# A graph network on one core: whole-array score products, sums ahead of transposes, packed feature sets in pooling

## The edit

Attention: the queries are copied into a tile with one more axis, in which the other half of the partitions is zero, so a product of all 128 rows with 128 columns takes the place of two of 64 rows with 64 columns; ScalarE makes 16 copies of queries in a batch instead of 8. TensorE's sums of b-2 are put ahead of the transposes of b+1. The small product of edge types is moved from the start of the node update to the end of the attention. Pooling: the products with ones take all four tiles of a batch at once, 2 in a batch instead of 8. The rows of features, 260 numbers each, lie densely in the `kv` tile in 8 sets instead of 6 with a stride of 512, and the small buffers (SETS, FEW) go from 6 and 3 to 8 and 4 (PSETS, PFEW). The renaming in the rest of pooling is left out below.

```diff
+PSETS = 8
+PFEW = 4
...
-        q = s("q", (P, FEW, BT, H, W))
+        q = s("q", (P, FEW, BT, 2, H, W))
...
                     for u in range(BT):
-                        act.activation(q[:, k % FEW, u, :, 0:WL], qT[:, :, bass.ds(rows[u], WL)], ACT.Copy).then_inc(m.q_ready, 1)
-                        act.activation(q[:, k % FEW, u, :, WL:W], qT[:, :, bass.ds(rows[BT + u], WH)], ACT.Copy).then_inc(m.q_ready, 1)
+                        for e in range(2):
+                            half = slice(e * DH, (e + 1) * DH)
+                            act.activation(q[half, k % FEW, u, e, :, 0:WL], qT[half, :, bass.ds(rows[u], WL)], ACT.Copy).then_inc(m.q_ready, 1)
+                            act.activation(q[half, k % FEW, u, e, :, WL:W], qT[half, :, bass.ds(rows[BT + u], WH)], ACT.Copy).then_inc(m.q_ready, 1)
...
+                for e in range(2):
+                    v.memset(q[(1 - e) * DH:(2 - e) * DH, :, :, e, :, :], 0.0).then_inc(m.q_clear, 1)
...
                         for i in range(2):
-                            for e in range(2):
-                                rows = slice(e * DH, (e + 1) * DH)
-                                last = pe.matmul(sc_ps[:, k % 2, e, i, u * HW:(u + 1) * HW], kT[rows, u, i, :],
-                                                 q[rows, k % FEW, u, :, :].rearrange("p h w -> p (h w)"),
-                                                 start=False, stop=u == BT - 1 and i == 1)
+                            last = pe.matmul(sc_ps[:, k % 2, i, :, u * HW:(u + 1) * HW], kT[:, u, i, :],
+                                             q[:, k % FEW, u, :, :, :].rearrange("p e h w -> p e (h w)"),
+                                             start=False, stop=u == BT - 1)
...
                 def step(b, n, k):
                     scores(b, n, k)
+                    if after(b, 2):
+                        sums(b - 2, None, (k - 2) % SETS)
                     if not isinstance(b, int) or b + 1 < BATCHES:
                         transposes(b + 1, n + 1 if k == SETS - 1 else n, (k + 1) % SETS)
-                    if after(b, 2):
-                        sums(b - 2, None, (k - 2) % SETS)
...
+                for h in range(H):
+                    last = pe.matmul(kT_ps[0:3, 0, :, :].rearrange("p i n -> p (i n)"), ee[:, h, :], wo[0:DH, h, :], start=h == 0, stop=h == H - 1)
+                last.then_inc(m.ew_ready, 1)
...
-    feat = g["kv"][:, :, :, 0:FROW]
+    feat = g["kv"][:, :, :, :].rearrange("p a b c -> p (a b c)")[:, 0:PSETS * BT * FROW].rearrange("p (a b c) -> p a b c", b=BT, c=FROW)
...
-                    if b >= SETS:
-                        pool.wait_ge(m.sums_ready, b - SETS + 1)
+                    if b >= PSETS:
+                        pool.wait_ge(m.sums_ready, b - PSETS + 1)
...
-                        for e in range(2):
-                            last = pe.matmul(out_ps[e * DH:(e + 1) * DH, k % 2, u * HW + 2 * W:(u + 1) * HW], ones_f[:, :],
-                                             wgt[:, k % 2, u, :, :].rearrange("p (a e) w -> p e a w", e=2)[:, e, :, :], start=True, stop=True)
+                    for e in range(2):
+                        last = pe.matmul(out_ps[e * DH:(e + 1) * DH, k % 2, 0:BT * HW].rearrange("p (u x) -> p u x", x=HW)[:, :, 2 * W:HW], ones_f[:, :],
+                                         wgt[:, k % 2, :, :, :].rearrange("p u (a e) w -> p e (u a) w", e=2)[:, e, :, :], start=True, stop=True)
```

More of the change, by code:

```diff
@@ L182, in build @@
                 a_placed = sb("a_placed", (3, NP_, H), BF16, src_st)
-                loaded = [nc.alloc_semaphore(f"feat_loaded{k}") for k in range(SETS)]
+                loaded = [nc.alloc_semaphore(f"feat_loaded{k}") for k in range(PSETS)]
                 features(nc, t, sb, pb, locals())
@@ L1116, in attention_edges @@
         out_ps = pb(st, "out_ps", (P, 2, 512))
-        with phase(nc, "ae", "turn", "q_ready", "sel_ready", "kT_ready", "kT_copied",
+        with phase(nc, "ae", "turn", "q_clear", "q_ready", "sel_ready", "kT_ready", "kT_copied",
                    "scores_ready", "own_ready", "top_ready", "low_ready", "exp_ready", "z_ready", "rz_ready",
-                   "att_ready", "weights_ready", "sums_ready", "added", "weights_loaded", ends=(loaded,)) as (block, m):
+                   "att_ready", "weights_ready", "sums_ready", "added", "weights_loaded", "ew_ready", ends=(loaded,)) as (block, m):
             @block.sync
@@ L1123, in _ @@
                 one = bass.ds(layer, 1)
-                wo, gam, bet, bo, ee, types, _, _ = update_parts(qT)
-                sp.wait_ge(m.q_ready, BATCHES * ROW)
+                wo, gam, bet, bo, ee, _, types, _, _ = update_parts(qT)
+                sp.wait_ge(m.q_ready, BATCHES * 2 * ROW)
                 sp.dma_start(ee[:, :, :], t["Ee"][one].rearrange("a p h n -> p (a h) n")).then_inc(m.weights_loaded, 16)
@@ L1249, in _ @@
                         add(b, b % SETS, rows, n)
+                _, _, _, bo, _, ew, _, _, _ = update_parts(qT)
+                v.wait_ge(m.ew_ready, 1)
+                v.tensor_tensor(ew, kT_ps[0:3, 0, :, :].rearrange("p i n -> p (i n)"), bo, ALU.add)
             @block.tensor
@@ L1263, in scores @@
                         pe.wait_ge(m.own_ready, b - 1)
-                    for e in range(2):
[L1265 to L1268, removed]
+                    for i in range(2):
+                        for e in range(2):
+                            pe.matmul(sc_ps[:, k % 2, i, e, :], ident_big[:, :], bc(marks[:, bass.ds(b * BT, BT), :], 2, H),
+                                      start=e == 0, stop=False)
+                    pe.wait_ge(m.q_ready, b * (2 * ROW) + 2 * ROW)
                     for u in range(BT):
@@ L1304, in _ @@
                     sums(b, None, b % SETS)
+                wo, _, _, _, ee, _, _, _, _ = update_parts(qT)
+                pe.wait_ge(m.weights_loaded, 96)
+                for h in range(H):
+                    last = pe.matmul(kT_ps[0:3, 0, :, :].rearrange("p i n -> p (i n)"), ee[:, h, :], wo[0:DH, h, :], start=h == 0, stop=h == H - 1)
+                last.then_inc(m.ew_ready, 1)
 def node_update(nc, t, sb, pb, g):
     hid, eps, totals = g["hid"], g["eps"], g["totals"]
-    wo, gam, bet, bo, ee, types, y, yn = update_parts(g["qT"])
+    wo, gam, bet, _, _, ew, types, y, yn = update_parts(g["qT"])
     with ExitStack() as st:
@@ L1313, in s @@
             return sb("nu_" + name, shape, dt, st)
-        ew = s("ew", (3, D))
         stats, mv, std, rstd = ln_buffers(s)
-        ew_ps, prod = pb(st, "ew_ps", (P, 512)), pb(st, "nu_prod", (P, 3, 512))
-        with phase(nc, "nu", "ew_ready", "ew_done", "hid_back", "used", "added+dve", "turn",
+        prod = pb(st, "nu_prod", (P, 3, 512))
+        with phase(nc, "nu", "hid_back", "used", "added+dve", "turn",
                    "ln_step", "std_ready", "scaled", "shifted", "done+act") as (block, m):
@@ L1324, in _ @@
             def _(pe):
[L1325 to L1328, removed]
                 for c in range(CHUNKS):
@@ L1335, in _ @@
                             pe.matmul(o, totals[:, h, nodes], wo[:, h, :], start=h == 0, stop=False)
-                        pe.matmul(o, types[:, nodes], ew[:, :], start=False, stop=True).then_inc(m.used, 1)
+                        pe.matmul(o, types[:, nodes], ew, start=False, stop=True).then_inc(m.used, 1)
             @block.gpsimd
@@ L1866, in s @@
             return sb("pe_" + name, shape, dt, st)
-        a_src = s("a_src", (3, FEW, BT, H, W), BF16)
+        a_src = s("a_src", (3, PFEW, BT, H, W), BF16)
         ones, ones_f = s("ones", (3, P), BF16), s("ones_f", (P, DH))
         awe, ab = s("awe", (P, H)), s("ab", (P, H))
-        sel = s("sel", (P, FEW, BT, W), BF16)
-        edge = s("edge", (P, FEW, BT, H))
+        sel = s("sel", (P, PFEW, BT, W), BF16)
+        edge = s("edge", (P, PFEW, BT, H))
         own = s("own", (P, 2, BT, H))
@@ L1901, in select @@
                 def select(b, k):
-                    if after(b, FEW):
-                        act.wait_ge(m.weights_ready, b - FEW + 1)
+                    if after(b, PFEW):
+                        act.wait_ge(m.weights_ready, b - PFEW + 1)
                         act.sem_inc(m.turn, 1)
-                    act.activation(sel[:, k % FEW, :, :], marks[:, bass.ds(b * BT, BT), 0:W], ACT.Copy, bias=1.0, scale=-1.0).then_inc(m.sel_ready, 1)
+                    act.activation(sel[:, k % PFEW, :, :], marks[:, bass.ds(b * BT, BT), 0:W], ACT.Copy, bias=1.0, scale=-1.0).then_inc(m.sel_ready, 1)
                 def sources(b, k):
                     rows = tile_rows(nc, mybir.EngineType.Activation, tile_row, b)
-                    if after(b, FEW):
-                        act.wait_ge(m.scores_ready, b - FEW + 1)
+                    if after(b, PFEW):
+                        act.wait_ge(m.scores_ready, b - PFEW + 1)
                     for u in range(BT):
                         for e in range(2):
```

(30 more changed lines are left out.)

22 lines of the change are left out of this document (11 added, 11 removed).

## The program it belongs to

```python
def _message_passing(h, src, tgt, et, Wq, bq, Wk, bk, Wv, bv, Ee, Wo, bo, n_nodes):
    Q = (h @ Wq.T + bq).reshape(-1, H, DH)
    K = (h @ Wk.T + bk).reshape(-1, H, DH)
    V = (h @ Wv.T + bv).reshape(-1, H, DH)
    scores = jnp.einsum('ehd,egd->ehg', Q[src], K[tgt]) / jnp.sqrt(jnp.float32(DH))
    attn = jax.nn.softmax(scores, axis=-1)
    msg = jnp.einsum('ehg,egd->ehd', attn, V[tgt]).reshape(-1, HID)
    msg = msg + Ee[et]
    proj = msg @ Wo.T + bo
    return jax.ops.segment_sum(proj, src, num_segments=n_nodes)
```

```python
score = a_s[:, src] + a_d[:, dst] + aw_e[:, None] * elem[None, :] + ab[:, None]
w = jnp.exp(-jax.nn.relu(score / 20.0))
dst_f = feats[:, dst]
seg = lambda vals: jax.ops.segment_sum(vals, src, num_segments=N)
pooled = jax.vmap(lambda wi, fi: seg(wi[:, None] * fi))(w, dst_f)
row_sum = jax.vmap(lambda wi: seg(wi))(w)
out = pooled / row_sum[:, :, None]
```

## The kernel as it stood

| | before |
|---|---|
| time, median of 3 runs | 4945.29 us (4937.62 to 4949.57) |
| the profiled execution | 4938.27 us, span 4936.4 us |
| TensorE products (PE) busy | 3502.0 us (71%), 36105 records |
| TensorE weight loads (PEld) busy | 2732.3 us (55%) |
| VectorE (DVE) busy | 2735.4 us (55%) |
| ScalarE (ACT) busy | 1428.3 us (29%) |
| GpSimd (POOL) busy | 2421.1 us (49%) |
| 2000 to 2250 us (attention): PE, DVE, ACT, POOL busy | 198.05, 156.66, 94.35, 144.72 us; granted clock 0.94 |
| 4250 to 4500 us (pooling): PE, DVE, ACT, POOL busy | 154.58, 114.69, 59.77, 164.87 us; granted clock 0.50 |

### One profiled run, no edit

The page is one execution under the profiler, slowest core; times in us unless marked ns, Lnnn a source line. Parts: engine busy times, 40 slices in busy tenths (PEclk is TensorE's granted clock), DMA queues, the critical chain, the costliest instruction groups (busy, mean ns, idle before and its releaser), DMA issues. The chain is left out here.

```text
span 4936.4 us, 110710 instructions
## 1 busy us (share of the span) xinstructions
PE 3502.0 (71%) x36105; PEld 2732.3 (55%) x36105; DVE 2735.4 (55%) x8902; ACT 1428.3 (29%) x5904; POOL 2421.1 (49%) x2373
## 2 busy tenths in 40 slices
PE   4666553777887787788777887777785646666677
PEld 3444331466676646666664566666563535555666
DVE  7666666466666545666665466666542434444523
ACT  0222220333333214333331333333222212222132
POOL 2666566455555325555551555555203566666201
PEclk9555555899889898999998999999877755555589
DMA  1110003455555314555551455555215633333000
GB/s 60 44 39 27 1 1 82 137 152 151 147 148 150 98 70 138 153 150 149 150 143 36 132 150 151 152 149 150 64 33 167 125 82 86 86 86 86 27 27 21
DMA packets 209056, 493.69 MB, mean 100 GB/s; under 512 B 73145, under 2 KB 97301, under 8 KB 207880
## 3 DMA queue, kind: packets, MB, share of 16 engines
q0 software_dynamic: 149120, 429.71, 31.2%
q1 hardware_dynamic: 59799, 62.33, 4.1%
HBM read 430.59 MB, written 62.94 MB: 100 GB/s over the span
## 5 line engine op out<-in xcount | busy, mean ns | idle before, releaser
L1142 POOL DMA_INDIRECT kv<-kv_table,slot_dst x1200 | 1218.6, 1016 | 920.3 <-PE out_ps L1288 619.9
L1288 PE MATMUL out_ps<-hid,kv 128*64 128x64 f32 x9984 | 544.9, 238 | 437.9 <-issue 405.2
L1288 PEld LDWEIGHTS out_ps<-hid,kv 128*64 128x64 f32 x9984 | 425.8, 147 | 584.1 <-issue 540.8
L1209 DVE TENSOR_REDUCE ae_own<-sc_ps 128x64 f32<-128x1024 f32 x312 | 382.1, 1225 | 629.2 <-DMA nodes_placed<-rows,node_pos 576.8
L1275 PE MATMUL sc_ps<-ae_q,ae_kT 64*128 64x64 f32 x9984 | 683.2, 291 | 19.5 <-ACT ae_kT L1151 19.5
L1275 PEld LDWEIGHTS sc_ps<-ae_q,ae_kT 64*128 64x128 f32 x9984 | 638.6, 203 | 92.5 <-ACT ae_kT L1151 47.8
L741 POOL DMA_INDIRECT edge_records<-rec_c,idx x416 | 423.2, 1017 | 348.3 <-ACT rec_c L501 225.2
L1193 DVE TENSOR_TENSOR totals<-totals,out_ps 128x32 f32 x2496 | 447.5, 179 | 209.9 <-DVE totals L1193 4.1
L1151 ACT ACTIVATE ae_kT<-kT_ps 128x512 f32<-128x512 f32 x624 | 340.3, 594 | 703.8 <-remote 591.7
L1890 POOL DMA_INDIRECT kv<-feature_table,slot_dst x412 | 421.1, 1022 | 219.6 <-DMA kv<-kv_table,slot_dst 117.6
L2009 PE MATMUL pe_out<-pe_wgt,kv 128*64 128x16 f32 x3328 | 275.2, 269 | 195.1 <-issue 127.8
(11 more groups left out here) (444 smaller groups left out, 5655.1 us busy)
## 6 DMA issues: line engine op xcount, KB each, us to landing
kv<-kv_table,slot_dst POOLq DMA_INDIRECT x1248
et_w<-in_EW SPq DMA_DIRECT2D x56, 192.5 KB
expert_in<-kv SPq DMA_DIRECT2D x14, 512.0 KB
et_xs<-expert_in SPq DMA_DIRECT2D x56, 128.0 KB, 3.7
expert_out<-et_o POOLq DMA_DIRECT2D x56, 128.0 KB, 3.4
edge_records<-rec_c,idx POOLq DMA_INDIRECT x416
kv<-feature_table,slot_dst POOLq DMA_INDIRECT x416
nodes_placed<-kv SPq DMA_DIRECT2D x12, 512.0 KB
```

The source lines that it names most:

```text
L1142: pool.indirect_dma_start(kv[:, b % SETS, u, :], None, kv_d, bass.IndirectOffsetOnAxis(ap=slot_dst[:, b * BT + u:b * BT + u + 1], axis=0), ...
L1209: v.tensor_reduce(own[:, j, :, :].rearrange("p g x -> p (g x)"), sc_ps[:, j, :, :, :].rearrange("p e i (x w) -> p (e i x) w", w=W), axis=A ...
L1288: last = pe.matmul(o[e * DH:(e + 1) * DH, :], kv[:, k, u, D + head * DH:D + (head + 1) * DH], wgt[:, k % 2, u, at * H:(at + 1) * H, :].rea ...
```

## A guess before measuring

With no engine saturated, batch period was the bound: TensorE's queue in attention, GpSimd's gathers behind the limit in pooling. Savings of 78 us and 62 us took 4945.29 to 4805 us, range 4690 to 4950.

## Timing with the edit

New time over old: 0.9604, so faster.

| | before | after |
|---|---|---|
| time, median of 8 runs each | 4947.43 us (4929.22 to 4961.48) | 4753.73 us (4741.53 to 4757.62) |
| ratio, 95% interval | | 0.9604 (0.9585 to 0.9623) |
| the profiled execution's span | 4936.4 us | 4755.8 us |
| attention, first to last reduction of scores | 970.9 to 3508.6: 2537.7 us | 979.8 to 3330.8: 2351.0 us |
| pooling, first to last reduction of scores | 3971.5 to 4617.7: 646.2 us | 3793.3 to 4437.3: 644.0 us |

The change makes the kernel 4.0% faster. The stage spans come from the first and last start of VectorE's reduction in each stage. Of the 180.6 us by which the span shrank, attention gave 186.7 us and pooling 2.2 us; 8.9 us were lost ahead of attention's first reduction; attention's first transposes already start 9.7 us later there (969.93 against 960.26 us), so the loss lies ahead of the changed code.

A forecast was written before the change was run, and what follows sets the result against it.

The forecast's parts named there:

- 78 us from attention: Attention: 0.25 us saved per batch, from wide scores (0.1) and sums first (0.15), times 312 batches.
- 62 us from pooling: Pooling: 0.6 us saved per batch times 104, with fewer row-sum products and eight sets.
- I read the period as set by TensorE's queue of work: Attention: VectorE's reduction and ScalarE's key copy wait for TensorE's semaphores, so TensorE's queue sets the 6.90 us period.
- sixteen of twice the columns save weight loads: Attention scores: sixteen double-width records replace 32 taking 2.00 us; an estimated 0.1 us saved per batch.
- Having the sums first: Attention: sums ahead of transposes free their key/value set and weights earlier, given 0.15 us per batch.
- ScalarE's eight extra copies of queries: Attention: the added query copies fall into ScalarE's idle time; no cost was put on them.
- Of the 1.2 us in between I expect half: Pooling: between the 6.2 us period and GpSimd's 5.0 us of gathers per batch, 0.6 us is saved.
- The strongest way to slower: Attention: sums no longer cover 1.09 us of key copies; 0.6 us exposed per batch, about 5070 us; slower 0.18.

## Afterwards

### Why the prediction was right in its time and wrong in its parts

The forecast was 4805 us (4690 to 4950), faster with a chance of 0.74; measured were 4753.73 us against 4947.43. Its sum was 78 us from attention and 62 us from pooling. Attention gave 187 us and pooling 2. That the time came out in the range is in part luck: one term was 109 us too small, the other 60 us too large.

The main cause of the gain is the smaller number of TensorE products in a batch of attention, 36 instead of 44, through the halved number of score products (a float32 product shows as two records, a transpose as one). With the wide score products alone the kernel took 0.9579 of its time before (0.9557 to 0.9601), as large a share as the whole change's 0.9604; with the new order alone it took 1.0013 (0.9997 to 1.0028). Both were measured on another chip, where the kernel before took 5060.11 us. The products save no time where they stand: the block of scores takes 2.03 us after and 2.00 before. They count because TensorE stops while GpSimd issues its run of four gathers, and takes up the rest of the batch only 0.3 to 0.9 us after the run, which is 5.65 to 5.82 us after the run began in the timelines of six kernels. From the first gather to the stop I count 28.5 to 31.5 products in these timelines, though the stop came anywhere from 3.9 to 5.4 us after the run began. (Counted in records it is some 48 to 54; the runs do not tell which of the two counts.) What is left is then the batch's products less about 30 and less the two or three that came before the run: before 24 records of sums (0.96 us), after 4 (0.38 us). GpSimd waits for the end of these sums before it starts its next run, so the loop closes: 6.88 us before, 6.33 after. Two tests bear this out. With half of the gathers left out, nothing stops, and the kernel took 4120.12 us without the change and 4123.81 with it, one run each. With 8 tiny products added to the kernel after, to make 44 again, 24 records were left once more, and the ratio to before rose to 0.9839 (0.9804 to 0.9874); its period, 7.08 us at a granted clock of 0.95, is no shorter than that of the kernel before, 6.89 at 1.00 and 7.27 at 0.81. In the timeline the period grew by 0.68 us, of which at most 0.40 is the tiny products' own time.

Point by point:

- "I read the period as set by TensorE's queue of work, though the rows do not say what holds it." Half right. The standstill does set the period, and VectorE and ScalarE do start when TensorE goes on. But they do not wait for its products: the scores that VectorE reduces from 2108.57 us ended at 2104.94, and the transposes that ScalarE copies from 2108.63 ended at 2105.97. All three engines are held, and what holds them is GpSimd's run of gathers: with two gathers instead of four in a batch the period fell to 5.0 us, the standstill was gone, and VectorE, with no idle time before its reduction, became the limit.
- "sixteen of twice the columns save weight loads, but hardly streaming, an estimated 0.1 us." This is the term that was mis-sized. The time of the scores was priced, and it is unchanged. The price lay in how far into the batch TensorE comes before it stops. At nearly the same granted clock the period fell from 6.89 us (mean clock 1.00) to 6.38 (0.98), 0.51 us, or 159 us in 312 batches.
- The rest of attention's 187 us, some 28 us by difference, most likely goes with the granted clock. In the kernel before, a stretch of 100 us with a mean clock of 0.81 shows a period of 7.27 us, and stretches between 0.81 and 1.00 follow each other; after, all stretches looked at are between 0.97 and 1.00. The prediction had no term for this. The rows behind it are below.
- "Having the sums first frees their key/value set and their weights earlier; I give that 0.15 us." Wrong for the order alone: it brings nothing, and 22 of 32 records are left at the stop, where 24 were. Beside the wide products it stays open: the ratios, 0.9579 without the order and 0.9604 with it, overlap, but they come from two chips, and the period was 6.58 us at a clock of 0.95 without it and 6.38 at 0.98 with it.
- "ScalarE's eight extra copies of queries fall into its idle time." Right: ScalarE's busy time rose by 530 us, and the wide products alone, with all these copies, took the kernel to 0.9579.
- Pooling: "Of the 1.2 us in between I expect half." This step failed. I took GpSimd's 5.0 us of gathers as a limit behind TensorE, to be approached by taking work from TensorE. But the period is the run of gathers plus the 1.1 us until the stopped engines and GpSimd are let go on, and neither fewer products nor two more sets shorten either: 646.2 us before, 644.0 after. The 1.1 us are not a wait for TensorE's sums either: the run of gathers at 3843.21 us in the kernel after needs sums that ended at 3839.64. Half of the gathers took pooling to 4.36 us a batch without the change and 4.39 with it.
- The strongest way to slower, copies of keys laid bare by the new order: in the kernel after, scores begin 0.27 us after the transposes end (2104.47 to 2104.74), but this lies within the run of gathers (2103.72 to 2109.07), and with the new order alone the kernel took 1.0013, so it cost nothing that can be seen.

The periods by clock come from these rows of the reduction (count, duration in ns, first and last start), of the kernel before from 1300 to 1400 us (clock 0.81) and from 2300 to 2400 us (1.00):

```profile
L1209 DVE TENSOR_REDUCE ae_own<-sc_ps x14: 1224/1225/1226, 1304.0 to 1398.5; 128x64 f32<-128x1024 f32 x14
...
L1209 DVE TENSOR_REDUCE ae_own<-sc_ps x15: 1224/1225/1226, 2298.9 to 2395.4; 128x64 f32<-128x1024 f32 x15
```

and of the kernel after from 2300 to 2400 us (0.98):

```profile
L1214 DVE TENSOR_REDUCE ae_own<-sc_ps x16: 1224/1225/1225, 2301.1 to 2396.8; 128x64 f32<-128x1024 f32 x16
```

The periods are 94.5 / 13 = 7.27, 96.5 / 14 = 6.89 and 95.7 / 15 = 6.38 us. The clock of each stretch is that of the busy-time table by stretch:

```profile
1300.00:1400.00 100.00, 87.31 (x1044) 73.38 (x1044) 59.95 (x214) 36.75 (x166) 58.71 (x56) 0.81 0.52 147
2300.00:2400.00 100.00, 75.55 (x1111) 63.28 (x1110) 64.25 (x240) 38.43 (x179) 58.77 (x59) 1.00 0.53 150
```

```profile
2300.00:2400.00 100.00, 80.30 (x941) 71.28 (x937) 68.63 (x252) 67.94 (x312) 68.97 (x64) 0.98 0.58 164
```

The last three columns are granted clock, DMA share and GB/s. In the stretch at 0.81 TensorE is busy longest, 87.31 us of 100, for the fewest batches.

### What to carry to other kernels

When several engines start within a few tenths of a microsecond of each other, period after period, check for each whether what it waits for had long been there, look for what lets all of them go, and follow it round until the loop closes; here it was a run of gathers on an engine that looked half idle. In such a loop a product is worth what it moves behind or ahead of the stop, not its own duration, and removing work that runs while the loop is held elsewhere, as in pooling, was worth nothing here. Compare periods at a like granted clock: in the kernel before the period was 6.89 us in a stretch at 1.00 and 7.27 in one at 0.81. The lever that was left unused is the run of gathers itself: half as many, with the other half of the rows left out, took the kernel from about 5060 to 4120 us.

### What the runs showed of the hardware

While GpSimd issues gathers one after the other, TensorE in attention gets through some 30 products and then falls to one or a few records at a time, 0.70 us or about twice that apart, until shortly after the run. In the kernel before VectorE and ScalarE are held with it (1.82 and 2.14 us idle), although their inputs are there. At the start of pooling in the kernel before, where GpSimd fills the ring without waiting, this goes on for 20 us: the scores of VectorE's third reduction end at 3985.51 us, and the reduction starts at 3998.00, after 20.26 us of idle time. A piece of that timeline:

```profile
3986.73 1.00 POOL L1890 DMA_INDIRECT kv<-feature_table,slot_dst  x1 [0.30 <-issue]
3987.26 0.18 PEld L2009 LDWEIGHTS pe_out<-pe_wgt,kv 128*64 128x64 f32 x1 [0.41 <-issue]
3987.96 0.18 PE L2009 MATMUL pe_out<-pe_wgt,kv 128*64 128x16 f32 x1 [1.01 <-issue]
...
3988.67 0.18 PEld L2009 LDWEIGHTS pe_out<-pe_wgt,kv 128*64 128x64 f32 x1 [1.23 <-issue]
...
3988.69 0.42 PE L2011 MATMUL pe_out<-pe_wgt,pe_ones_f 128*64 128x32 f32 x2
```

Weight loads and products come 0.70 to 0.71 us apart (3987.26, 3987.96, 3988.67), the last time several at once. What is shared between GpSimd's gathers and the other engines was not found; nor do the runs tell the issuing from the traffic of the gathers, as half of the gathers halves both. It is not the rows' length alone: in the kernel before, VectorE waits 1.8 us a batch with rows of 512 numbers in attention and as long with rows of 260 in pooling. Nor is 30 a fixed number, since pooling, where TensorE waits for weights within the run, shows fewer. The Trainium skill's page "Runtime: NRT & Kernel Launch", section "Instruction fetch mechanics", says that each engine fetches its instructions in blocks over a DMA queue of its own; a fetch held up by the gathers is thus one thing to look at, but no run here tests it, and the profile's two instruction queues show only 64 and 73 packets in the whole kernel before.

The number of moving columns made no difference up to 64: float32 records of 64, 32 and 4 columns took 62 ns (2.00 us for 32), 62 ns (1.98 us) and 69 ns (1.04 us for 15). With 128 columns a record took 127 ns (2.03 us for 16). The section "Instruction Overhead" of the page "TensorEngine Tiling (Array Packing)" in the Trainium skill says that a product of one column has the latency of one of 60; the trace agrees for 4, 32 and 64 columns.
